# A state-space layer with three following layers: silu and softplus as single ScalarE functions, and one of four product tiles on GpSimd in sixteen steps

## The chip, the cores and the metric

The kernel runs on one core of a Trainium2 chip. Its engines work side by side, each through its own list of instructions in a fixed order: TensorE (PE; its weight loads are listed as PEld), VectorE (DVE), ScalarE (ACT), GpSimd (POOL) and SyncE (SP), which here only starts transfers. Semaphores tie the lists together. The metric is the device time of one execution in microseconds. Three runs of the kernel before took 366.40, 366.54 and 366.56 us; the median is 366.54.

## What is computed

The input x is 2 x 1024 tokens of 128 numbers. Four layers follow each other, each adding to x a function of its normalised value. The first is a selective state-space layer with 256 inner channels (d) and 16 states (n):

```
xr  = layernorm(x) @ in_proj_w + in_proj_b ;  x_in, res = halves of xr
xc  = silu(conv_b + sum over k of x_in[t-3+k] * conv_w[k])
d_raw, B, C = split(xc @ x_proj_w + x_proj_b)
delta = softplus(d_raw @ dt_proj_w + dt_proj_b)
h[t] = exp(delta * A) * h[t-1] + (delta * xc) * B[t]      (for each d and n)
y[t] = sum over n of h[t] * C[t],  plus xc * D_skip
x   += (y * silu(res)) @ out_proj_w + out_proj_b
```

The second and the fourth multiply layernorm(x) with the signs of a weight. The third is a gated layer: it normalises again, takes four products k, u, g_in and g_out, and runs h[t] = sigmoid(k)[t-1] * h[t-1] + u * sigmoid(g_in) * (1 - sigmoid(k)) over the tokens; h * sigmoid(g_out) goes through an output weight. All values are 32-bit floats.

## The kernel before

The 2048 tokens are four chunks of 512 (0 to 3; two chunks are one batch). The scan over tokens is one DVE instruction for 128 channels, one n and 512 tokens, so a chunk takes 16 **steps**, one for each n, of two scans. There are 64 steps in all. In step s:

- ACT makes `bxT` (L657): u = delta * xc, held with tokens on the partitions as `uT`, times the column of B for n, in four tiles of 128x256. Then it makes the decays `dA` (L667), two exp passes over 128x512.
- PE turns `bxT` back into two PSUM banks `bx` (L949).
- DVE scans `dA` and `bx` into `hst` (L919).
- POOL multiplies `hst` by the C row of n, spread over the partitions in `crep`, into `hC` (L475); in steps 61 and 63 DVE does it (L927).
- PE adds the turned `hC` to the banks `yT` (L1121), four steps later.

Each buffer is one of a few in turn: four of `bxT`, three banks of `bx`, six of `dA`, four each of `hst` and `hC`.

Around the steps stand two stages. **Stage 1** of a chunk prepares its scan: xln (normalised x, POOL, L403; for chunk 0 on DVE), its transpose xlnT, the convolution as products xc0 and xc1, the gate products res0 and res1, proj, pj, the two products dt0 and dt1, delta, u, uT, and the columns bT. Silu is there half * (1 + tanh(half)): ACT halves the product (L528 and L544) and takes tanh (L536, L552), DVE multiplies (L756 for xc, L765 for sres). Softplus is relu(z) + ln(1 + exp(-|z|)) with a correction of rounding: ACT takes abs, relu, exp and ln (L578, L579, L584, L587), DVE forms c1 (L780), POOL subtracts and adds (L414, L420), DVE adds (L797). For chunk 0 stage 1 runs in two halves of 256 tokens. **Stage 2** of a chunk takes its y through the rest of the layers: yev, yp, yg, op, x1, ffn1, x2, the normalisation rstd2 (a chain of small POOL operations on 128x4), xs (POOL, L448), base (POOL, L455), its transpose xsT, the gate products (L1050), tgi, tk, tgo, the second scan, wo, x3, ffn2, x4 and the store. For chunk 3 it runs in two halves.

The order on every engine is written out by hand: time is cut into slots, two for each step, and the tables S1_FIRST, S1_EARLY, S1, S2, S2_LATE and S2_DRAIN give for each task of a chunk its slot, counted from the chunk's first step. A slot is no time; it says only between which steps a task stands in the list of its engine. ACT reads functions from table sets; `table_set` (L490) loads another set where the function wanted is in a set other than the last one loaded.

## Time and profile before

| | |
|---|---|
| median of three runs | 366.54 us |
| profiled execution | 364.67 us, span 362.9 us |
| PE busy | 281.8 us (78%), 1672 instructions |
| DVE busy | 271.2 us (75%), 446 |
| ACT busy | 268.7 us (74%), 537 |
| POOL busy | 248.5 us (68%), 211 |
| mean granted TensorE clock | 0.907 of full speed |

The span runs from the first to the last instruction. A busy share is an average over stages that have different limits, so the same numbers are taken again for stretches of the run. Such a line gives the start and end of the stretch, its length, the busy time and count of PE, PEld, DVE, ACT and POOL in this order, the granted clock, the mean share of the transfer engines and GB/s. A timeline gives start and length of an instruction or of several of one kind in a row, its engine, line and operands, and in brackets how long its engine stood idle before it and what ended that. A line of waits names the waiting instruction, the one waited for, the total, the number of times and the longest.

### The profile page before, as it was taken

Reading aid. Unit: us, or ns where it says so; the run is one execution under the profiler, and the core shown is the slowest. Engines: PE = TensorE matmul, PEld = TensorE weight load, DVE = VectorE, ACT = ScalarE, POOL = GpSimd, SP = SyncE. Lnnn points to the kernel's source line nnn. Section 1 sums busy time; section 2 is a strip of 40 time slices with the busy share of each in tenths; the row PEclk is TensorE's granted clock in tenths of the full one; section 3 lists DMA queues with packets and bytes.
Section 4 is the critical chain, followed back from the end, with each engine's and each line's share of the span. In section 5 each row is a group of like instructions: output and inputs, shape, how many; then the busy total and the mean of one; then the engine's idle time right before and its main releaser. Section 6 shows DMA issues by size and latency. Waiting matters only on the chain.

```text
span 362.9 us, 5287 instructions
## 1 busy us (share of the span) xinstructions
PE 281.8 (78%) x1672; PEld 218.8 (60%) x1672; DVE 271.2 (75%) x446; ACT 268.7 (74%) x537; POOL 248.5 (68%) x211
## 2 busy tenths in 40 slices
PE   5976796847996893698997796499685957887594
PEld 5644563637764583685665595487465945667383
DVE  3557588548679587794499889989799995997065
ACT  2168998779999899839999699699985995131140
POOL 2136465459979559899975669999756799618822
PEclk9698698688999898789999989789998999999788
DMA  7306003030022030300230200303202060000101
GB/s 213 101 5 237 1 0 116 2 123 0 4 116 116 2 116 0 126 0 2 116 116 0 101 20 0 123 2 116 116 4 116 2 173 2 0 0 3 29 0 31
DMA packets 8910, 21.27 MB, mean 59 GB/s; under 512 B 1258, under 2 KB 6356, under 8 KB 6836
## 3 DMA queue, kind: packets, MB, share of 16 engines
q1 hardware_dynamic: 8596, 20.16, 15.6%
q10 hardware_dynamic: 288, 0.79, 0.6%
q8 instruction: 14, 0.23, 0.3%
q14 instruction: 12, 0.10, 0.1%
HBM read 19.63 MB, written 1.31 MB: 58 GB/s over the span
## 4 chain that ended last, share of the span: by engine, by line
PE 25%; ACT 17%; DVE 12%; issue 10%; POOL 3%; DVEq 0%; ACTq 0%; POOLq 0%
ACT bxT L657 8%; PE bx L949 7%; ACT dA L667 5%; PE yT L1121 5%; PE side L1050 4%; DVE hst L919 4%; PE side L962 2%; PE side L968 2%; DVE st L728 1%; DVE delta L797 1%; DVE tgi L866 1%; PE bx L1050 1%; PE side L993 1%; POOL rstd L390 1%; DVE yg L819 1%
## 5 line engine op out<-in xcount | busy, mean ns | idle before, releaser
L475 POOL TENSOR_TENSOR hC<-hst,crep 128x1024 f32<-128x1024 f32 x62 | 151.1, 2451 | 59.2 <-DVE hst L919 43.3
L657 ACT ACTIVATE bxT<-uT,bT 128x256 f32<-128x256 f32 x256 | 108.5, 497 | 0.1
L949 PE MATMUL bx<-ident,bxT 128*128 128x128 f32 x512 | 76.2, 294 | 34.4 <-DVE hst L919 18.8
L949 PEld LDWEIGHTS bx<-ident,bxT 128*128 128x128 f32 x512 | 63.6, 151 | 53.3 <-ACT bxT L657 21.2
L919 DVE TENSOR_TENSOR_SCAN hst<-dA,carry,bx 128x512 f32<-128x512 f32 x64 | 77.8, 1263 | 21.1 <-PE bx L949 16.9
L919 DVE TENSOR_TENSOR_SCAN hst<-dA,bx 128x512 f32<-128x512 f32 x64 | 75.2, 1207 | 19.0 <-PE bx L949 12.6
L667 ACT ACTIVATE dA<-delta,aneg 128x512 f32<-128x512 f32 x128 | 84.7, 711 | 0.0
L1121 PE MATMUL yT<-ident,hC 128*128 128x128 f32 x512 | 72.2, 289 | 0.0
L1121 PEld LDWEIGHTS yT<-ident,hC 128*128 128x128 f32 x512 | 63.3, 150 | 7.8 <-issue 6.6
L1050 PE MATMUL side<-xT,wkg 128*128 128x512 f32 (+1 forms) x62 | 28.6, 567 | 2.1 <-ACT xT L602 1.3
L993 PE MATMUL side<-xlnT,wtap 128*128 128x512 f32 (+1 forms) x64 | 28.3, 581 | 0.5 <-ACT xlnT L518 0.5
L383 POOL TENSOR_SCALAR ve<-mv 128x4 f32<-128x4 f32 (+1 forms) x19 | 5.7, 302 | 28.2 <-DVE mv L731 27.9
L390 POOL TENSOR_TENSOR rstd<-ve,halves 128x4 f32<-128x4 f32 (+2 forms) x19 | 21.2, 1117 | 1.6
L602 ACT ACTIVATE xT<-side 128x512 f32<-128x512 f32 (+1 forms) x10 | 5.4, 544 | 19.2 <-PE side L949 19.2
L993 PEld LDWEIGHTS side<-xlnT,wtap 128*128 128x128 f32 x64 | 12.4, 206 | 9.6 <-issue 8.1
L728 DVE BATCH_NORM_STATS2 st<-xt 128x6 f32<-128x128 f32 x64 | 14.2, 281 | 5.2 <-DMA xt<-in_L_attn_a_x_dram 4.7
L414 POOL TENSOR_TENSOR delta<-scc,delta 128x1024 f32<-128x1024 f32 (+1 forms) x4 | 8.7, 2182 | 12.1 <-DVE delta L780 12.0
L1050 PEld LDWEIGHTS side<-xT,wkg 128*128 128x128 f32 x62 | 11.1, 205 | 6.1 <-issue 3.2
L968 PE MATMUL side<-fft,xT 128*128 128x128 f32 x52 | 8.3, 305 | 7.1 <-issue 6.9
L518 ACT ACTIVATE xlnT<-side 128x512 f32<-128x512 f32 (+1 forms) x5 | 2.6, 512 | 15.0 <-PE side L949 14.9
L403 POOL TENSOR_SCALAR xln<-xt,mv,rstd 128x128 f32<-128x128 f32 x12 | 13.2, 1109 | 0.0
L448 POOL TENSOR_SCALAR xs<-xt,mv,sxs 128x128 f32<-128x128 f32 x16 | 12.6, 800 | 0.8 <-PE side L949 0.7
(170 smaller groups left out, 412.4 us busy)
## 6 DMA issues: line engine op xcount, KB each, us to landing
crep<-bc_scr SPq DMA_DIRECT2D x16, 1024.0 KB, 4.5
xt<-in_L_attn_a_x_dram SPq DMA_DIRECT2D x4, 256.0 KB, 3.9
...
```

Source lines behind the costliest of these rows:

```text
L390: nc.gpsimd.tensor_tensor(rstd[i][:, 0:n, j0:j1], ve[i][:, 0:n, j0:j1], halves[:, 0:n, j0:j1], ALU.pow).then_inc(s_rstd[norm_place(i)], 1)
L403: last = nc.gpsimd.tensor_scalar(xln[:, j, :], xt[:, c, j, :], mv[c][:, j, 0:1], rstd[c][:, 0, j:j + 1], ALU.subtract, ALU.mult)
L475: nc.gpsimd.tensor_tensor(hC[:, s % N_HC], hst[:, s % N_H], crep[:, q % N_CREP, s % PER_CREP, :].unsqueeze(1).broadcast_to([128, H, CT]), ...
L657: last = nc.scalar.activation(bxT[:, t % N_BXT, j, :], uT[:, par, j, :], ACT.Copy, scale=bT[:, par, j, n:n + 1])
L667: nc.scalar.activation(dA[:, s % N_DA, h, :], delta[:, par, h, :], ACT.Exp, scale=aneg[:, h, n:n + 1]).then_inc(dA_done, 1)
L728: nc.vector.bn_stats(st[i][:, j, :], src[:, j, :]).then_inc(s_bst[norm_place(i)], 1)
L919: nc.vector.tensor_tensor_scan(out=hst[:, s % N_H, h, :], data0=dA[:, s % N_DA, h, :], data1=src, initial=0.0 if first else carry[:, n, h: ...
L949: last = nc.tensor.transpose(bank[:, j * 128:(j + 1) * 128], src[:, j, :], ident[:, :])
L968: last = nc.tensor.matmul(bank[:, j * D:(j + 1) * D], src[:, j * 128:(j + 1) * 128], fft[:, :], start=True, stop=True)
L993: last = nc.tensor.matmul(bank[:, 0:n], wtap[:, t, h * 128:(h + 1) * 128], xlnT[:, t0 + t:t1 + t], start=(t == 0), stop=(t == KC - 1))
L1050: nc.tensor.matmul(bank[:, 0:t1 - t0], wkg[:, lo:lo + 128], xT[:, t0:t1], start=True, stop=True).then_inc(ready[h], 1)
L1121: last = nc.tensor.matmul(yT[q][:, j * DI + h * 128:j * DI + (h + 1) * 128], hC[:, r % N_HC, h, t:t + 128], ident[:, :], is_transpose=True ...
```

## The change

The slots of all six tables are drawn anew, which the diff shows by two lines. The rest:

- xc, sres and delta are each written by one ACT pass from PSUM, with the functions Silu and Softplus and the bias in the pass. The scratch tiles sca, scc and scd, the DVE and POOL operations of both formulas, and the doubled biases go. Silu, Softplus and exp are in three table sets.
- xln of chunks 1 to 3 and xs are x * scale + shift instead of (x - mean) * scale; POOL makes the shifts in small extra operations.
- In the sixteen steps of POOL_STEPS the fourth tile of `bxT` is made by POOL, three steps ahead in its list (AHEAD), and PE waits for both parts. DVE multiplies by C in steps 46, 56 and 63.
- The loads of A_log and of the ffn weight go from SP's queue to ACT's; exp and sign of them stand earlier on ACT.

```diff
+AHEAD = 3
+POOL_STEPS = (0, 6, 9, 10, 11, 19, 20, 21, 25, 33, 34, 35, 36, 41, 48, 52)
+VECTOR_STEPS = (46, 56, 63)
...
-    stats=-38, rstd=-23, xln=-36, xb=-35, xlnp=-30, xlnT=-29, xc0=-28, xh0=-25, xc1=-27, xh1=-20, res0=-24, xc=-22,
+    stats=-35, rstd=-13, xln=-38, xb=-36, xlnp=-39, xlnT=-26, xc0=-26, sx0=-20, xc1=-22, sx1=-19, res0=-20, sr0=-10,
...
             # GpSimd
+                if 1 <= i < NCH:
+                    pool.wait_ge(s_rstd[0], i + 1)
+                    nc.gpsimd.tensor_tensor(nmr[i][:, :], mv[i][:, :, 0], rstd[i][:, 0, :], ALU.mult).then_inc(s_nmr, 1)
+                    pool.wait_ge(s_nmr, 2 * i - 1)
+                    nc.gpsimd.tensor_scalar(nmr[i][:, :], nmr[i][:, :], -1.0, None, ALU.mult).then_inc(s_nmr, 1)
...
-                        last = nc.gpsimd.tensor_scalar(xln[:, j, :], xt[:, c, j, :], mv[c][:, j, 0:1], rstd[c][:, 0, j:j + 1],
-                                                       ALU.subtract, ALU.mult)
+                        last = nc.gpsimd.tensor_scalar(xln[:, j, :], xt[:, c, j, :], rstd[c][:, 0, j:j + 1],
+                                                       nmr[c][:, j:j + 1], ALU.mult, ALU.add)
...
-                if "soft" in now and p:
-                    pool.wait_ge(s_c1, p + 1)
-                    nc.gpsimd.tensor_tensor(delta[:, c % 2, :, t0:t1], scc[:, :, t0:t1], delta[:, c % 2, :, t0:t1],
-                                            ALU.subtract).then_inc(s_soft, 1)
...
+                    nc.gpsimd.tensor_tensor(nms[:, j0:j1], inrm[:, j0:j1], shift[:, j0:j1], ALU.mult).then_inc(s_nms, 1)
...
-                        nc.gpsimd.tensor_scalar(xs[:, j, :], xt[:, c, j, :], mv[NORM2][:, j, 0:1], sxs[:, j:j + 1],
-                                                ALU.subtract, ALU.mult).then_inc(s_xs, 1)
+                        nc.gpsimd.tensor_scalar(xs[:, j, :], xt[:, c, j, :], sxs[:, j:j + 1], nms[:, j:j + 1],
+                                                ALU.mult, ALU.add).then_inc(s_xs, 1)
...
             def step(s, half):
+                a = s + AHEAD
+                if half == 0 and by_pool(a):
+                    ca, n = a // NS, a % NS
+                    pool.wait_ge(s_uT, 2 * (ca + 1))
+                    pool.wait_ge(s_bT, s1_through(ca))
+                    if a >= N_BXT:
+                        pool.wait_ge(bx_ready, 2 * (a - N_BXT) + 2)
+                    nc.gpsimd.tensor_scalar(bxT[:, a % N_BXT, TJ - 1, :], uT[:, ca % 2, TJ - 1, :],
+                                            bT[:, ca % 2, TJ - 1, n:n + 1], 0.0, ALU.mult, ALU.add).then_inc(bxP_done, 1)
...
             # ScalarE
-                        nc.scalar.activation(sca[:, h, t0:t1], plan["1", p, f"xc{h}"][:, 0:n], ACT.Identity, scale=0.5,
-                                             bias=hcb[:, h:h + 1]).then_inc(s_xh[h], 1)
...
-                            nc.scalar.activation(scd[:, :, t0:t1], sca[:, :, t0:t1], ACT.Tanh).then_inc(s_tx, 1)
...
+                        table_set("silu_and_others")
+                        nc.scalar.activation(xc[:, c % N_XC, h, t0:t1], plan["1", p, f"xc{h}"][:, 0:n], ACT.Silu,
+                                             bias=hcb[:, h:h + 1]).then_inc(s_xc[h], 1)
...
+                        table_set("silu_and_others")
+                        nc.scalar.activation(sres[:, c % N_SRES, h, t0:t1], plan["1", p, f"res{h}"][:, 0:n], ACT.Silu,
+                                             bias=vec[:, R_INR + h:R_INR + h + 1]).then_inc(s_sres[h], 1)
...
-                            nc.scalar.activation(scc[:, h, t0:t1], zp, ACT.Abs, bias=zb)
-                            nc.scalar.activation(sca[:, h, t0:t1], zp, ACT.Relu, bias=zb).then_inc(s_abs[h], 1)
...
+                        table_set("softplus")
+                        nc.scalar.activation(delta[:, par, h, t0:t1], plan["1", p, f"dt{h}"][:, 0:n], ACT.Softplus,
+                                             bias=vec[:, R_DTB + h:R_DTB + h + 1]).then_inc(s_delta[h], 1)
...
-                    for j in range(TJ):
+                    for j in range(TJ - by_pool(s)):
...
+                    table_set("exp_and_others")
                     for h in range(H):
                         nc.scalar.activation(dA[:, s % N_DA, h, :], delta[:, par, h, :], ACT.Exp,
...
             # TensorE
                     pe.wait_ge(bxT_done, t + 1)
+                    if by_pool(t):
+                        pe.wait_ge(bxP_done, pooled(t))
```

How the lists of instructions change is shown at three places. A row is the line in the program, the operation, and what it writes from what.

On ACT, ahead of the first step, from pj of the first half of chunk 0 on. Before:

```order
L558 ACTIVATE pj<-side1,xpb 48x256
L490 ACT_TABLE_LOAD
L576 ACTIVATE scc<-side2,vec 128x256
L576 ACTIVATE scc<-yT0,vec 128x256
L584 ACTIVATE scc<-scc 128x2x256
L558 ACTIVATE pj<-yT1,xpb 48x256
L587 ACTIVATE scd<-scc 128x2x256
L576 ACTIVATE scc<-side0,vec 128x256
L576 ACTIVATE scc<-side1,vec 128x256
```

The same place in the changed kernel:

```order
L553 ACTIVATE pj<-side1,xpb 48x256
L500 ACT_TABLE_LOAD
L567 ACTIVATE delta<-side2,vec 128x256
L553 ACTIVATE pj<-yT0,xpb 48x256
L567 ACTIVATE delta<-side0,vec 128x256
L567 ACTIVATE delta<-yT1,vec 128x256
L567 ACTIVATE delta<-side1,vec 128x256
L500 ACT_TABLE_LOAD
L546 ACTIVATE sres<-side2,vec 128x256
```

Four passes write delta itself where abs, exp and ln wrote scratch, and a second table load stands behind them, ahead of the gates' silu.

On ACT, during the steps of chunk 0, where stage 1 of chunk 1 stands, from pj (before) and from the gates' silu (now) on. Before:

```order
L558 ACTIVATE pj<-side0,xpb 48x512
L667 ACTIVATE dA<-delta,aneg 128x512 x2
L544 ACTIVATE scc<-side1,hrb 128x512
L544 ACTIVATE scc<-side2,hrb 128x512
L552 ACTIVATE scd<-scc 128x1024
L578 ACTIVATE scc<-side1,vec 128x512
L579 ACTIVATE sca<-side1,vec 128x512
L657 ACTIVATE bxT<-uT,bT 128x256 x4
L578 ACTIVATE scc<-side2,vec 128x512
L579 ACTIVATE sca<-side2,vec 128x512
L490 ACT_TABLE_LOAD
L584 ACTIVATE scc<-scc 128x1024
```

The same tasks in the changed kernel:

```order
L500 ACT_TABLE_LOAD
L546 ACTIVATE sres<-side1,vec 128x512
L546 ACTIVATE sres<-side2,vec 128x512
L553 ACTIVATE pj<-side0,xpb 48x512
L639 ACTIVATE bxT<-uT,bT 128x256 x3
L500 ACT_TABLE_LOAD
L651 ACTIVATE dA<-delta,aneg 128x512 x2
L500 ACT_TABLE_LOAD
L567 ACTIVATE delta<-side1,vec 128x512
L522 ACTIVATE xlnT<-ident 128x3
L525 ACTIVATE xlnT<-side2 128x512
```

Three loads stand where one stood: into silu, back to exp for the decays, and into softplus. The bxT here has three tiles instead of four.

On POOL, after the last step, where the two halves of chunk 3 go through rstd2 and xs (ve5, rstd5, inrm and sxs are the halves' second norm, ve6 and rstd6 the third norm of chunk 2). Before, from the third norm of chunk 2 on:

```order
L390 TENSOR_TENSOR rstd6<-ve6,halves 128x4
L383 TENSOR_SCALAR ve5<-mv5 128x2
L386 COPY ve5<-mv5 128x2
L390 TENSOR_TENSOR rstd5<-ve5,halves 128x2x2
L431 TENSOR_TENSOR nrm<-rstd5 128x2
L432 TENSOR_SCALAR grow<-rstd5 128x2
L433 TENSOR_TENSOR mrs<-mv5,rstd5 128x2
L436 TENSOR_SCALAR nrme<-nrm 128x2
L438 TENSOR_SCALAR shift<-mrs 128x2
L440 TENSOR_TENSOR inrm<-nrme,halves 128x2
L442 TENSOR_TENSOR sxs<-inrm,rstd5 128x2
L448 TENSOR_SCALAR xs<-xt,mv5,sxs 128x128 x4
```

In the changed kernel, from the end of the first half's chain on:

```order
L436 TENSOR_TENSOR inrm<-nrme,halves 128x2
L438 TENSOR_TENSOR sxs<-inrm,rstd5 128x2
L440 TENSOR_TENSOR nms<-inrm,shift 128x2
L447 TENSOR_SCALAR xs<-xt,sxs,nms 128x128 x2
L385 TENSOR_SCALAR ve5<-mv5 128x2
L388 COPY ve5<-mv5 128x2
L392 TENSOR_TENSOR rstd5<-ve5,halves 128x2x2
L427 TENSOR_TENSOR nrm<-rstd5 128x2
```

The two tiles xs of the first half stood behind the second half's whole chain, together with the second half's; they now stand ahead of it, and the norm of chunk 2 has moved behind both.

## Rows read from the trace of the kernel before

**Rows 1.** Busy time by stretch; columns: stretch, length, then each engine's busy time

```profile
37.75:109.50 71.75, 58.80 (x309) 42.06 (x310) 49.17 (x56) 65.32 (x129) 48.07 (x24) 0.87 0.12 46
109.50:181.80 72.30, 55.99 (x342) 43.37 (x340) 52.41 (x63) 63.77 (x127) 60.47 (x43) 0.91 0.16 60
181.80:249.70 67.90, 55.22 (x362) 45.17 (x361) 62.75 (x100) 60.70 (x120) 53.61 (x36) 0.92 0.18 64
249.70:303.46 53.76, 39.05 (x280) 32.64 (x278) 48.50 (x72) 48.10 (x102) 41.48 (x36) 0.97 0.20 69
303.46:320.00 16.54, 14.40 (x93) 11.10 (x94) 14.11 (x14) 4.02 (x7) 11.65 (x8) 1.00 0.00 1
```

**Rows 2.** ACT's waits, 37.75 to 303.46: us in total, times, longest

```profile
ACT uT L593 <- PE side L1036: 5.9, 2, 3.0
ACT xlnT L518 <- PE side L949: 4.7, 2, 4.1
ACT scc L578 <- DVE sres L765: 1.4, 1, 1.4
```

**Rows 3.** ACT's groups, 37.75 to 303.46: count | busy, mean ns | idle before

```profile
L490 ACT ACT_TABLE_LOAD x6 | 7.7, 1283 | 0.2
L578 ACT ACTIVATE scc<-side,vec 128x512 f32<-128x512 f32 x6 | 4.1, 686 | 5.2 <-PE side L1027 3.9 <-DVE sres L765 1.4
L536 ACT ACTIVATE scd<-sca 128x1024 f32<-128x1024 f32 x3 | 3.2, 1059 | 0.2
```

**Rows 4.** Timeline of ACT around a table load: start, length, instruction

```profile
133.08 0.69 ACT L579 ACTIVATE sca<-side,vec 128x512 f32<-128x512 f32 x1
133.65 1.72 ACT L657 ACTIVATE bxT<-uT,bT 128x256 f32<-128x256 f32 x4
135.38 1.28 ACT L490 ACT_TABLE_LOAD   x1
136.68 1.06 ACT L584 ACTIVATE scc<-scc 128x1024 f32<-128x1024 f32 x1
```

**Rows 5.** Timeline of POOL and DVE near 149 us

```profile
148.83 2.37 POOL L475 TENSOR_TENSOR hC<-hst,crep 128x1024 f32<-128x1024 f32 x1 [1.33 <-PE yT L1121]
149.28 2.99 DVE L797 TENSOR_TENSOR delta<-delta,scd 128x1024 f32<-128x1024 f32 x1
```

**Rows 6.** POOL's groups over the whole run

```profile
L448 POOL TENSOR_SCALAR xs<-xt,mv,sxs 128x128 f32<-128x128 f32 x16 | 12.6, 800 | 0.8 <-PE side L949 0.7
L455 POOL TENSOR_SCALAR xt<-xt,grow,shift 128x128 f32<-128x128 f32 x16 | 9.0, 582 | 0.0
L464 POOL TENSOR_SCALAR kb<-tk 128x256 f32<-128x256 f32 x4 | 2.0, 494 | 5.7 <-ACT tk L610 5.7
```

**Rows 7.** Timeline before the first step

```profile
19.18 1.89 PE L993 MATMUL side<-xlnT,wtap 128*128 128x256 f32 x8
22.36 1.03 PE L1013 MATMUL side<-xc,xpw 128*48 128x256 f32 x4 [1.29 <-issue]
26.98 0.47 ACT L558 ACTIVATE pj<-yT,xpb 48x256 f32<-48x256 f32 x1 [0.20 <-PE yT L1013]
34.54 0.74 DVE L802 TENSOR_TENSOR u<-delta,xc 128x512 f32<-128x512 f32 x1
37.75 1.70 ACT L657 ACTIVATE bxT<-uT,bT 128x256 f32<-128x256 f32 x4
```

**Rows 8.** Timeline after the last step

```profile
334.07 1.04 POOL L390 TENSOR_TENSOR rstd<-ve,halves 128x4 f32<-128x4 f32 x1
338.84 1.60 POOL L448 TENSOR_SCALAR xs<-xt,mv,sxs 128x128 f32<-128x128 f32 x2
341.15 1.57 POOL L448 TENSOR_SCALAR xs<-xt,mv,sxs 128x128 f32<-128x128 f32 x2 [0.71 <-PE side L949]
343.04 1.92 PE L1050 MATMUL bx<-xT,wkg 128*128 128x256 f32 x4
351.94 0.33 PE L956 MATMUL side<-ident 128*128 128x128 f32 x1
```

232 lines of the change are left out of this document (79 added, 153 removed).

## Prediction

> **What bounds the kernel now.** I read the busy time by stretch first, then ScalarE's (ACT's) own waits, then single instructions. The stretches cut the run at the first bxT (37.75 us), at the first scans of the next three chunks, and at 303.46, where ACT has issued its last decay dA. The reader is to see in [rows 1] that ACT is the fullest engine of the first two chunks (65.32 of 71.75 us, 63.77 of 72.30), that VectorE (DVE) passes it in the third (62.75 of 67.90 against 60.70), and that in the fourth neither is full while DVE and POOL still have work after ACT has stopped. Over the 265.7 us that ACT feeds the scans it is busy 65.32 + 63.77 + 60.70 + 48.10 = 237.9 and waits 27.8. So the feed cannot end sooner than ACT's work allows, and what the change is worth there is ACT's work plus the part of its waits that goes. [rows 2] tell where some of these waits come from: 5.9 us for uT (behind delta and u on DVE), 4.7 for xlnT (behind xln on POOL), 1.4 for sres on DVE. All three chains are shortened by the change.
>
> **ACT's work while it feeds (37.75 to 303.46).** Removed for each of chunks 1 to 3: eight passes over 128x512 and four over 128x1024. [rows 3] show one group of each kind, 0.686 us (six in all; the three groups like it lie within 0.016) and 1.059 us (three in all; the other three groups within 0.017). Neighbours overlap: in [rows 4] the pass at 133.08 lasts 0.69 and the next begins 0.57 later, so a pass takes 0.12 less of the engine than it lasts. 24 x 0.57 + 12 x 0.94 = 25.0 us go. Added: four silu and two softplus per chunk, 18 over 128x512. Neither function is in this trace. The nearest rows are the 0.686 pass, which reads the same PSUM tile with the same kind of bias, and, as the upper end, 1.059; below 0.57 nothing speaks for a gain, since every 128x512 pass from PSUM here lasts about the same. I take 0.57 net: 10.3 us (upper end 16.9). One product tile of sixteen steps goes to POOL: four take 1.72 [rows 4], one fewer saves about 0.42, x 16 = 6.7 us.
>
> What is added beside that is table loads. By the order of instructions 23 stand from the first bxT on, against 6 before: silu, softplus and exp now alternate, seven, eight and eight times in the first three chunks. One lasts 1.283 [rows 3], and [rows 4] show that it starts 0.01 after the pass ahead (133.65 + 1.72 = 135.37) and that the next pass starts 0.02 after its end. Only the overlap of 0.12 is lost besides. 17 x 1.40 = 23.8 us. ACT's work therefore changes by -25.0 + 10.3 - 6.7 + 23.8 = +2.4 us: the shorter formulas are paid back in loads, and nothing is won on ACT's own time.
>
> The Trainium skill, "ScalarE: Activation LUTs", section "What ACT_TABLE_LOAD costs", gives the same load of about 1283 ns but adds a drain of about 1380 to each switch; by it the 17 would cost 45 us (an estimate from that page), 21 more than I count. The six loads here show no such gap.
>
> **ACT's waits.** The DVE operations between ACT's passes and the next product vanish (xc, sres, the two-step softplus remainder, the addition into delta); only u stays. They were dear when POOL ran: the addition at 149.28 lasted 2.99 us beside a POOL multiply that began at 148.83 and took 2.37 [rows 5]. POOL loses its two subtractions and additions per chunk and gets xln as multiply-then-add. The rows for that are xs, 0.800 in the old form, and the base update, 0.582 for the same 128x128 in the new one [rows 6]; I take 0.58. The new POOL tile, 128x256, is bounded by 0.494 (same shape, constants for scalars [rows 6]) and 1.6 (two tiles of the old form); I take 0.6, from the same shape: 16 x 0.6 = 9.6 us, about what the new xln and xs and the removed additions free several times over. PE now waits for that tile too; it is issued three steps ahead, in the POOL queue in front of multiplies that wait for scans, so the wait is normally over. Where a tile of a new chunk waits for uT, the multiply behind it waits as well; that I cover with the range.
>
> I let the three waits of [rows 2] go, 5.9 + 4.7 + 1.4 = 12.0 us, and keep the other 15.8, which are for products that PE makes in its fixed order. The feed then shortens by 12.0 - 2.4 = 9.6 us. Ends: no wait goes (+2.4) or all go (-25.4). DVE's third chunk, where it is the fullest engine, loses a chunk's share of those operations, so it can follow; it takes one multiply by C more than before (three, at other steps), at most the 2.37 that POOL needs for one [rows 5].
>
> The Trainium skill, "SBUF — State Buffer", section "Who interferes with whom", says that a DVE operation with two SBUF inputs and a POOL operation exclude each other for the whole instruction. 2.99 us for the one addition agrees with it; by it the removed operations are worth more to both engines than their quiet length.
>
> **Before the first step (0 to 37.75).** PE ends the convolution of chunk 0 at 19.18 + 1.89 = 21.07 either way, and the projection starts at 22.36 [rows 7], waiting for xc from DVE. Now one silu follows the product directly, and the first half's projection starts with the convolution's end: 1.2 us sooner; I let the second half's pj end 1.5 sooner, 25.9 instead of 27.45. From there to the end of u it took 35.28 - 27.45 = 7.8 us. Now: one product and softplus passes, ending about 28.1, then u (0.74) and its hops, 29.1. ACT then has a load, four silu over 128x256 and two small copies, 3.4 us to 31.5, then two uT, and the first bxT at about 32.7 instead of 37.75: -5.0. The load for exp after it is in the 17. Ends: -2 (each added pass at its upper price and one more wait for uT) and -7 (the silu slip in while u is made). Two loads move from SP's queue to ACT's, one ahead of the weights, which start one issue later; that lies inside the range.
>
> **After the last step (320 to the end).** In [rows 8] the first half's xs (two tiles) starts at 338.84, after the second half's chain of small POOL operations, and the second half's at 341.15, ending at 342.72. POOL now makes the first half's xs before the second half's chain and puts the third norm of chunk 2 behind both. That takes the norm out from between the two (its power alone 1.04, at 334.07; about 1.3 with its first step) and puts two tiles and one small operation in, about 1.2; the second xs then has no wait of 0.71 and lasts 0.4 less, but ffn1 of the first half now stands behind a transpose of the second, about 1 us. I count 1.5. PE makes 16 gate products from 343.04 to 351.94, 0.56 each; three of them now run before the second half is there: 1.7. Together -3.2 (ends 0 and -6). The stretch 303.46 to 320 I leave as it is.
>
> **Sum.** -5.0 - 9.6 - 3.2 = -17.8 us against the profiled execution's own 364.67, whose span is 362.9: 346.9. The median of the runs is 366.54, 1.87 above it, so 348.7.
>
> **Rivals.** (a) ACT's waits stay: they end in PE's order, not in DVE or POOL, and the loads delay pj and softplus as much as the shorter chains help. For it: ACT's work does not shrink. Against it: the three rows of [rows 2]. -5.0 + 2.4 - 3.2 gives 360.7. (b) The relief is larger: with DVE and POOL free of operations that exclude each other, 24 of the 27.8 us go, for the later half of the feed was not ACT's alone [rows 1]. -5.0 - 21.6 - 3.2 gives 336.7. (c) Slower: a switch of tables costs more than its row, because a function that this trace never runs has to be brought in each time. Place: the 17 added loads, on the engine that feeds the scans. From 17.8 / 17 = 1.05 us more per switch it is no longer faster; if a switch costs a second load's time, 17 x 1.28 = 21.8 us, it comes out at 370.5. Against it stand the gaps of 0.01 and 0.02 in [rows 4], for it only that exp, ln and tanh are all that they cover. The drain that the Trainium skill states, named above, is this rival with its own figure, and would give about 370 (an estimate).
>
> **How the numbers follow.** Forecast 0.52, own range 341 to 356; (a) 0.20; (b) 0.16; (c) 0.12. The range 335 to 362 takes in the forecast, (a) and most of (b), and leaves out (c) and a tail of (b). About 0.2% (0.7 us) is what a measurement of this kernel can tell. Forecast, (a) and (b) are faster, 0.88, of which I give 0.03 to no change at the upper edge of (a); (c) is slower, 0.12.
>
> **What would show it.** In the new profile: the first scan near 36 us; ACT's busy time between first bxT and last dA near 240, with 23 loads of 1.28 and no gap behind them; silu and softplus near 0.68 for 128x512; ACT's waits for uT and xlnT nearly gone; POOL's tile near 0.6; the first half's xs well before the second half's chain. Wrong if gaps appear at the loads, if silu or softplus last over 1 us, if PE waits for POOL's tile, or if ACT's waits remain above 25 us.

## The result, and the profile after

The changed kernel takes 335.42 us (median of four runs, 332.35 to 336.66) against 366.55 beside it: a ratio of 0.913 (95% interval 0.906 to 0.920). The forecast was 348.7 with a range from 335 to 362: the sign was right, the gain of 31 us is 13 us more than forecast, and the time lies at the lower edge of the range, below the 341 to 356 that the forecast gave itself. The profiled execution took 335.31 us, its span 333.5.

The busy time by stretch after the change is cut as in [rows 1]: at the four first scans, and at the end of the last scan (columns: stretch, length, then PE, PEld, DVE, ACT and POOL busy with their instructions, clock, DMA share, GB/s).

```profile
34.99:100.07 65.08, 55.93 (x294) 38.66 (x295) 40.64 (x49) 62.80 (x117) 41.63 (x25) 0.87 0.13 50
100.07:166.67 66.60, 54.82 (x344) 41.98 (x342) 46.38 (x58) 66.27 (x125) 53.64 (x46) 0.95 0.17 65
166.67:229.14 62.47, 53.87 (x367) 42.51 (x366) 58.36 (x98) 60.17 (x115) 48.16 (x41) 0.97 0.19 69
229.14:287.02 57.88, 47.18 (x344) 38.30 (x342) 56.08 (x80) 48.57 (x101) 46.95 (x40) 1.00 0.19 65
287.02:333.50 46.48, 34.26 (x213) 27.70 (x211) 30.13 (x83) 11.06 (x26) 24.38 (x49) 0.96 0.04 12
```

In the second chunk ACT is busy 66.27 of 66.60 us: it hardly waits. In the fourth DVE is busy 56.08 of 57.88. Before, neither was so full in these places [rows 1]. The next rows are ACT's waits from the first bxT (31.62) to its last dA (283.40), as in [rows 2] (total, times, longest).

```profile
ACT xT L583 <- PE side L895: 6.4, 2, 4.7
ACT bT L560 <- PE side L967: 2.1, 1, 2.1
ACT xc L539 <- PE side L939: 1.0, 1, 1.0
ACT ysb L604 <- PE yT L1070: 0.9, 1, 0.9
ACT uT L574 <- PE side L983: 0.7, 1, 0.7
```

Of the three rows of [rows 2], 0.7 us for uT is left and nothing of the others; no wait of PE for POOL's tile appears either. The span splits as follows; the "lag" is the time from ACT's last dA to the end of the last scan, the "end" what comes behind that.

| part of the span | before | after | change | forecast |
|---|---|---|---|---|
| to the first bxT | 37.75 | 31.62 | -6.1 | -5.0 |
| feed: first bxT to last dA | 265.7 | 251.8 | -13.9 | -9.6 |
| of it ACT busy | 237.9 | 239.55 | +1.65 | +2.4 |
| of it ACT waiting | 27.8 | 12.2 | -15.6 | -12.0 |
| lag | 13.0 | 3.6 | -9.4 | 0 |
| end | 46.46 | 46.48 | 0 | -3.2 |
| sum | 362.9 | 333.5 | -29.4 | -17.8 |

The timeline of ACT in the third chunk of the changed kernel shows the new functions between their loads, as [rows 4] did for the old ones (start, length, instruction).

```profile
179.35 1.28 ACT L500 ACT_TABLE_LOAD   x1
180.65 0.69 ACT L546 ACTIVATE sres<-side,vec 128x512 f32<-128x512 f32 x1
181.35 1.28 ACT L500 ACT_TABLE_LOAD   x1
182.65 1.33 ACT L651 ACTIVATE dA<-delta,aneg 128x512 f32<-128x512 f32 x2
...
195.53 1.28 ACT L500 ACT_TABLE_LOAD   x1
196.83 1.27 ACT L567 ACTIVATE delta<-side,vec 128x512 f32<-128x512 f32 x2
```

A silu lasts 0.69 us, two softplus in a row 1.27, and each load 1.28 with the next pass 0.02 behind it. 23 such loads stand in the feed, as counted. The groups of POOL over the whole run answer to [rows 6] (count | busy, mean ns | idle before).

```profile
L474 POOL TENSOR_SCALAR bxT<-uT,bT 128x256 f32<-128x256 f32 x16 | 9.0, 565 | 6.6 <-ACT uT L574 6.6
L447 POOL TENSOR_SCALAR xs<-xt,sxs,nms 128x128 f32<-128x128 f32 x16 | 7.0, 447 | 0.9 <-issue 0.9
L410 POOL TENSOR_SCALAR xln<-xt,rstd,nmr 128x128 f32<-128x128 f32 x12 | 6.2, 522 | 0.0
```

The tile is 0.565 (0.6 was taken), xln 0.522 (0.58), and xs 0.447 where it was 0.800.

### The profile page after: what moved, and what is told of

The parts are those of the page before. It is cut to its first block and busy times, and to the rows that moved or that the text cites. A ratio compares the mean times of both kernels' runs of the same rounds, so it can differ in the third digit from the quotient of the medians.

```text
span 333.5 us, 5241 instructions
## 1 busy us (share of the span) xinstructions
PE 273.6 (82%) x1672; PEld 209.1 (63%) x1672; DVE 242.5 (73%) x419; ACT 265.9 (80%) x513; POOL 226.8 (68%) x229
## 5 line engine op out<-in xcount | busy, mean ns | idle before, releaser
L483 POOL TENSOR_TENSOR hC<-hst,crep 128x1024 f32<-128x1024 f32 x61 | 148.0, 2434 | 57.0 <-DVE hst L865 38.8
L639 ACT ACTIVATE bxT<-uT,bT 128x256 f32<-128x256 f32 x240 | 102.1, 498 | 0.0
L895 PE MATMUL bx<-ident,bxT 128*128 128x128 f32 x512 | 72.9, 284 | 20.9 <-ACT bxT L639 13.2
L865 DVE TENSOR_TENSOR_SCAN hst<-dA,carry,bx 128x512 f32<-128x512 f32 x64 | 77.5, 1261 | 15.8 <-PE bx L895 8.9
L895 PEld LDWEIGHTS bx<-ident,bxT 128*128 128x128 f32 x512 | 59.6, 146 | 39.4 <-ACT bxT L639 20.8
L1070 PE MATMUL yT<-ident,hC 128*128 128x128 f32 x512 | 69.8, 282 | 3.1 <-ACT ysb L604 3.1
L1070 PEld LDWEIGHTS yT<-ident,hC 128*128 128x128 f32 x512 | 61.0, 147 | 10.2 <-issue 8.4
L997 PE MATMUL side<-xT,wkg 128*128 128x512 f32 (+1 forms) x62 | 28.2, 564 | 4.5 <-DVE xt L839 2.4
L939 PE MATMUL side<-xlnT,wtap 128*128 128x512 f32 (+1 forms) x64 | 30.3, 615 | 0.9 <-DVE wtap L678 0.8
L385 POOL TENSOR_SCALAR ve<-mv 128x4 f32<-128x4 f32 (+1 forms) x19 | 4.3, 228 | 29.8 <-DVE mv L713 29.3
L939 PEld LDWEIGHTS side<-xlnT,wtap 128*128 128x128 f32 x64 | 13.1, 220 | 11.1 <-issue 8.9
L997 PEld LDWEIGHTS side<-xT,wkg 128*128 128x128 f32 x62 | 10.5, 194 | 10.6 <-issue 8.5
L474 POOL TENSOR_SCALAR bxT<-uT,bT 128x256 f32<-128x256 f32 x16 | 9.0, 565 | 6.6 <-ACT uT L574 6.6
L974 PE MATMUL side<-pj,dtw 16*128 16x512 f32 (+1 forms) x18 | 8.9, 601 | 5.1 <-ACT pj L553 5.1
L454 POOL TENSOR_SCALAR xt<-xt,grow,shift 128x128 f32<-128x128 f32 x16 | 11.3, 719 | 0.0
L902 PE MATMUL side<-ident 128*128 128x128 f32 x70 | 10.0, 308 | 1.6 <-POOL ident L375 1.6
```

Source lines behind the costliest of these rows:

```text
L483: nc.gpsimd.tensor_tensor(hC[:, s % N_HC], hst[:, s % N_H], crep[:, q % N_CREP, s % PER_CREP, :].unsqueeze(1).broadcast_to([128, H, CT]), ...
L639: last = nc.scalar.activation(bxT[:, t % N_BXT, j, :], uT[:, par, j, :], ACT.Copy, scale=bT[:, par, j, n:n + 1])
L865: nc.vector.tensor_tensor_scan(out=hst[:, s % N_H, h, :], data0=dA[:, s % N_DA, h, :], data1=src, initial=0.0 if first else carry[:, n, h: ...
L895: last = nc.tensor.transpose(bank[:, j * 128:(j + 1) * 128], src[:, j, :], ident[:, :])
L902: nc.tensor.transpose(bank[:, 0:128], ident[:, :], ident[:, :])
L939: last = nc.tensor.matmul(bank[:, 0:n], wtap[:, t, h * 128:(h + 1) * 128], xlnT[:, t0 + t:t1 + t], start=(t == 0), stop=(t == KC - 1))
```

## The experiments

Three questions stood: which part of the change carries the 31 us, since ACT's own work did not shrink; what the loads cost; and what closed the lag. The prediction's theory was that shorter chains on DVE and POOL let the waits go; the rival, that the waits are set by the slots, the order in which PE and DVE meet the work. Each expectation names its own theories for its run. All runs are collected first. "Start" to "end" are those of the one profiled run; the start varied between 28.2 and 31.7 us among kernels that issue the same there, and between 35.0 and 37.8 among those of before, so small differences in it mean nothing. The ratio is to the kernel before on the same chip; its interval is 0.5 to 1.2% to either side, so ratios closer than about 0.01 are not told apart by it. The end, too, varies without a cause in the program: nine kernels issue the same there, with the same order (after, e3, e5, e10, e13, e14, e15, e17, e18), and their ends lie from 44.8 to 46.5 us.

| run | time | ratio | start | feed | ACT waits in feed | lag | end |
|---|---|---|---|---|---|---|---|
| before | 366.5 | 1 | 37.8 | 265.7 | 27.8 | 13.0 | 46.5 |
| after | 335.4 | 0.913 | 31.6 | 251.8 | 12.2 | 3.6 | 46.5 |
| e1 DVE's steps old | 338.3 | 0.924 | 30.1 | 254.9 | 15.3 | 7.2 | 44.2 |
| e2 stage 2 slots old | 355.1 | 0.969 | 30.0 | 265.9 | 25.9 | 11.1 | 45.8 |
| e3 no POOL tiles | 337.6 | 0.923 | 30.3 | 256.4 | 10.5 | 3.6 | 45.6 |
| e4 norm 3 earlier | 332.3 | 0.909 | 29.8 | 252.2 | 12.5 | 3.6 | 45.1 |
| e5 no loads | 319.6 | 0.872 | 27.9 | 238.7 | 30.5 | 3.6 | 46.5 |
| e6 xln, xs old form | 337.9 | 0.920 | 30.2 | 252.3 | 12.6 | 3.6 | 49.1 |
| e7 all slots old | 357.9 | 0.974 | 30.8 | 269.4 | 22.9 | 11.1 | 44.8 |
| e8 before, new stage 2 slots | 368.0 | 1.007 | 35.1 | 275.5 | 37.2 | 8.4 | 48.5 |
| e9 8 loads fewer | 335.8 | 0.918 | 30.1 | 253.0 | 23.9 | 3.6 | 44.4 |
| e10 middle slots old | 349.7 | 0.956 | 28.3 | 268.6 | 28.0 | 3.6 | 44.8 |
| e11 drain slots old | 334.1 | 0.913 | 31.7 | 250.5 | 10.7 | 3.6 | 46.2 |
| e12 before, late slots, DVE's steps | 364.2 | 0.998 | 35.0 | 276.3 | 37.6 | 3.6 | 47.8 |
| e13 middle, front old | 343.4 | 0.943 | 30.5 | 262.8 | 22.7 | 3.6 | 44.8 |
| e14 middle, one gate old | 343.4 | 0.942 | 29.9 | 259.4 | 19.5 | 3.6 | 45.7 |
| e15 middle, chunk end old | 336.1 | 0.921 | 29.9 | 254.7 | 15.1 | 3.6 | 46.0 |
| e16 norm 3 earlier, drain old | 332.5 | 0.914 | 30.0 | 251.9 | 11.9 | 3.6 | 45.2 |
| e17 middle, x2 old | 336.3 | 0.918 | 29.9 | 257.5 | 17.0 | 3.6 | 45.7 |
| e18 middle old but for four numbers | 339.2 | 0.928 | 28.2 | 259.2 | 19.3 | 3.6 | 46.2 |

### Which part carries the gain

e1, DVE's multiplies in the two steps of before:

```diff
-VECTOR_STEPS = (46, 56, 63)
+VECTOR_STEPS = (61, 63)
```

> The changed kernel with DVE multiplying by C in steps 61 and 63 as before, instead of 46, 56 and 63. In the changed kernel the last scan ends 3.6 us after ACT's last dA, before it was 13.0 us; this is to find where these 9.4 us came from. Theory A (DVE's step 56 relieves POOL while POOL is busy with the normalisation and xs of chunk 2): the lag after ACT's last dA goes back to 10 us or more, and the time rises by 5 to 9 us, to 340 to 344. Theory B (the slots of stage 2) or theory C (DVE and POOL enter the last chunk with less to do): the lag stays below 6 us and the time within 2 us of 335.4.

e2, the three stage 2 tables (S2 for chunks 0 and 1, S2_LATE for chunk 2, S2_DRAIN for chunk 3) as before:

```diff
 S2 = dict(
-    yev=10, yp=10, yg=10, op=13, x1=14, rstd1=14, x1p=16, x1T=17, ffn1=17, x2=20, rstd2=20, xs=20, base=34, xsp=29,
+    yev=10, yp=12, yg=11, op=14, x1=14, rstd1=14, x1p=15, x1T=19, ffn1=17, x2=18, rstd2=19, xs=20, base=31, xsp=27,
...
 S2_LATE = dict(
-    yev=8, yp=8, yg=7, op=12, x1=14, rstd1=15, x1p=15, x1T=16, ffn1=15, x2=16, rstd2=17, xs=17, base=37, xsp=25,
+    yev=11, yp=9, yg=10, op=13, x1=14, rstd1=15, x1p=15, x1T=20, ffn1=18, x2=18, rstd2=18, xs=18, base=33, xsp=24,
...
 S2_DRAIN = dict(
-    yev=16, yp=13, yg=16, op=19, x1=27, rstd1=22, x1p=23, x1T=28, ffn1=26, x2=32, rstd2=25, xs=26, xsp=44, xsT=33,
+    yev=13, yp=9, yg=19, op=20, x1=22, rstd1=23, x1p=25, x1T=22, ffn1=27, x2=30, rstd2=26, xs=30, xsp=39, xsT=41,
...
```

> The changed kernel with the three slot tables of stage 2 (S2, S2_LATE, S2_DRAIN) as before. Theory B: the lag after ACT's last dA goes back to 10 us or more, and the time rises to 341 to 346. Theories A and C: the lag stays below 6 us. The part after the last scan took 46.5 us in both kernels; the old S2_DRAIN makes it 1 to 3 us shorter if the late norm of chunk 2 costs what the reordering of xs gains, and leaves it at 46.5 if neither matters.

e3, ACT makes every product tile (two waits for POOL's tiles go with them):

```diff
-POOL_STEPS = (0, 6, 9, 10, 11, 19, 20, 21, 25, 33, 34, 35, 36, 41, 48, 52)
+POOL_STEPS = ()
```

> The changed kernel without POOL's product tiles: ACT makes all four in every step (6.4 us more on ACT over the feed, of which 14 of 16 tiles lie in chunks 0 to 2). If ACT's work bounds the feed there: first bxT to last dA goes from 251.8 to 257 or 258, time 340 to 342. Rival (DVE, PE and POOL are as full as ACT, a tile less helps little): less than 2 us, 334 to 337.

e6, xln and xs as subtract-then-multiply:

```diff
-xs[:, j, :], xt[:, c, j, :], sxs[:, j:j + 1], nms[:, j:j + 1], ALU.mult, ALU.add
+xs[:, j, :], xt[:, c, j, :], mv[NORM2][:, j, 0:1], sxs[:, j:j + 1], ALU.subtract, ALU.mult
```

> The changed kernel with xln and xs as subtract-then-multiply again: 8 and 12 instructions of the feed at 0.80 us instead of 0.56 and 0.45, about 6 us of POOL's time. Theory A, POOL waits some 57 us for scans and products in the feed and has room: no more than 1 us slower, 335.4 to 336.5. Rival B, the form of xln is what shortened the chain to xlnT (before, ScalarE waited 4.7 us there): the wait for xlnT returns, about 1 us per chunk, 338 to 340 us.

e7 is e2 with the three stage 1 tables as before too (the names of the removed steps mapped: xh to sx, rh to sr, delta to u); its first new lines are

```diff
 S1 = dict(
-    stats=-43, rstd=-73, xln=-47, xb=-40, xlnp=-45, xlnT=-40, xc0=-38, sx0=-32, xc1=-35, sx1=-32, res0=-32, sr0=-27,
...
+    stats=-41, rstd=-73, xln=-46, xb=-46, xlnp=-39, xlnT=-38, xc0=-38, sx0=-34, xc1=-35, sx1=-31, res0=-32,
...
```

e8 is the other way round: the kernel before with nothing but the three stage 2 tables of the changed one, e2's diff read backwards on it.

> The changed kernel with all six slot tables as before (the names of the removed steps mapped on the new ones): the functions, the forms, the POOL tiles and VectorE's three multiplies, and no slot redrawn. With the stage 2 slots alone put back the time was 355.1. Theory A, the redrawn stage 2 slots carry the gain in the feed and stage 1's add the start: the start is about 3 us later, 357 to 362 us, still faster than before. Theory B, the functions gain nothing without slots, the loads (32 of them in this order) eat what the shorter formulas gave: 364 to 372. Theory C, stage 1's slots hardly matter once the chains are short: 354 to 356.

> The kernel before with nothing but the three stage 2 slot tables of the changed kernel. Theory A, the redrawn slots need the short chains of the new functions: with the long ones VectorE and POOL are not free at those slots, and the time is 362 to 370 us. Rival B, the slots were simply better and would have served the old formulas as well: about 20 us faster than before, 346 to 350 us.

**What follows.** The POOL tiles and DVE's steps are worth a few us each, near what the intervals tell. e1 met none of its theories: the lag comes back by 3.6 us, to 7.2, and not to 10. In e3 ACT works 6.4 us more in the feed (246.0) and the feed grows by 4.7, between its two theories. e6 fits neither theory in place: the form of xln and xs shows nowhere in the feed, and its 2.5 us stand in the end, 49.1 against 46.5 (and 44.8 to 46.5 in the other kernels of that order), where two xs take 1.59 instead of 0.88 us twice. The large piece is the stage 2 slots: without them 20 of the 31 us are gone (0.969 against 0.913), far more than theory B of e2 allowed (341 to 346), and the feed is 265.9, no shorter than before. Yet the slots gain nothing by themselves: e8 is 0.7% slower than before (interval 1.002 to 1.012), with 37 us of ACT's waits. The stage 2 slots alone are worth +2.5 us (e8, ratio 1.007), everything else without them -11 (e2), and both together -31. What in the rest the slots need is not fully shown: e1, e3 and e6 take away DVE's steps, the tiles and the forms one at a time and keep most of the gain, so the functions or the new stage 1 slots remain, and no run has the new stage 2 slots with the new functions on the old stage 1 slots. e7's number lies with its theory A (357 to 362), though not for its reason, a later start: beside e2 it has 6.4 us more of ACT's work, as 32 loads stand in the whole run in place of 27, and the feed is 3.5 us longer.

### Where in the slots

e10 has the middle table alone (S2, chunks 0 and 1) as before, e11 the drain table alone: the first and the third part of e2's diff.

> The changed kernel with the stage 2 slots of chunks 0 and 1 alone as before; the table for chunk 2 (it runs beside the last chunk's scans) and that for chunk 3 stay new. With all three as before the time was 355.1 and the stretch from the last dA to the last scan 11.1 us. Theory A, the table of chunk 2 carries the gain behind the last dA and much of that in the last chunk: the stretch stays at 3.6 us, chunks 1 and 2 are longer by 5 to 10 us together, 340 to 346. Rival B, all of it hangs on the slots in the middle: about 353.

> The changed kernel with the stage 2 slots of chunk 3 alone as before; they act after the last scan, save for a few that come before it. Theory A, they have no part in the feed: feed 252 us and 3.6 us from the last dA to the last scan as in the changed kernel, the end 44 to 49 us in place of 46.5, 333 to 338. Rival B, TensorE's order with the old slots, where chunk 3's first products stand among the last scans', holds back the last scans: the stretch after the last dA is 8 us or more, 340 and more.

The drain slots have no part in it (theory A of e11). The middle table carries 0.956 - 0.913, about 16 us, more than theory A of e10 allowed and less than B's 18, and the lag stays at 3.6. It stands in chunks 1 and 2 (73.0 and 71.2 us from scan to scan against 66.6 and 62.5). Its parts were put back one by one, in this order e13 (front), e14 (one gate), e15 (chunk end) and e17 (x2 alone):

```diff
-yp=10, yg=10, op=13, x1p=16, x1T=17, x2=20, rstd2=20, base=34
+yp=12, yg=11, op=14, x1p=15, x1T=19, x2=18, rstd2=19, base=31
...
-gi1=32, tgi1=35
+gi1=29, tgi1=32
...
-go1=37, tgo1=41, wo=41, rstd3=41, x3T=47
+go1=40, tgo1=43, wo=42, rstd3=43, x3T=46
...
-x2=20, rstd2=20
+x2=18, rstd2=19
```

> The changed kernel with the first twelve stage 2 slots of chunks 0 and 1 (output projection, first and second residual, the second norm, base) as before, all later ones new. With the whole middle table as before the time was 349.7. Theory A, the gate product in front of the convolution's second half is what counts: no more than 2 us slower than the changed kernel, 335 to 338. Rival B, the tiles of PSUM are handed on in the order of slots, and any group put back disturbs the chain: 340 and more.

> The changed kernel with two numbers of the middle table as before: the gate's product gi of the second half at slot 29 (now 32) and its tanh at 32 (now 35). At 29 the product stands in TensorE's order ahead of the convolution's second half, and ScalarE waited 5.5 us there for the convolution in one chunk. Theory A, this carries at least half of the 14 us: 342 to 350. Rival B, it is one of several places: 336 to 341.

> The changed kernel with the last stage 2 slots of chunks 0 and 1 as before (the second gate go, its tanh, the product with w_out, the third norm, x3 turned). They stand at the end of a chunk's 32 slots and beyond, where the next chunk's projection and uT are due. Theory A, uT waits there: 5.0 us of ScalarE's waits were for uT with the whole table as before, 340 to 344. Rival B, no part in it: 335 to 337.

> The changed kernel with x2 and its norm in chunks 0 and 1 at slots 18 and 19 as before (now 20 and 20), nothing else moved; u stands at slot 18, and VectorE then makes x2 and four norm statistics ahead of it. Theory A, this order carries the waits for uT that came back with the whole front group (343.4 us): uT waits 4 us or more, 340 to 345. Rival B, the waits come from the later products x1T and ffn1 in TensorE's order, and x2 alone changes little: 334 to 338.

e18 keeps x2, rstd2, gi1 and tgi1 new and puts the rest of the middle table back:

> The changed kernel with the middle stage 2 table as before but for four numbers, which stay new: x2 and its norm (20, 20) and the second half's gate product and tanh (32, 35). With the whole table old it took 349.7, with all of it new 335.4. Theory A, these two places are most of it: 335 to 340. Rival B, the places only work together with the rest (front products, chunk end): 344 to 350.

e14 is the plainest. The timeline of ACT in e14, in the second chunk, shows the gate's tanh, a load, the first silu and the wait for the second:

```profile
152.91 0.60 ACT L588 ACTIVATE tgi<-side 128x512 f32<-128x512 f32 x1
153.53 1.28 ACT L496 ACT_TABLE_LOAD   x1
154.82 0.69 ACT L535 ACTIVATE xc<-side,hcb 128x512 f32<-128x512 f32 x1
160.91 0.69 ACT L535 ACTIVATE xc<-side,hcb 128x512 f32<-128x512 f32 x1 [5.40 <-PE side L935]
```

PE's convolution of the second half in e14, and then the granted clock in that stretch (the last but two number of the row):

```profile
155.56 5.31 PE L935 MATMUL side<-xlnT,wtap 128*128 128x512 f32 x8 [2.69 <-ACT xc L535]
```

```profile
155.56:160.87 5.31, 5.31 (x10) 2.38 (x11) 0.00 (x0) 0.00 (x0) 2.07 (x2) 0.69 0.02 5
```

The banks of PSUM for such products are dealt out in turn, in the order of slots. With the gate's product ahead of it, the convolution's second half gets a bank that the first silu has yet to read, and that silu stands behind the tanh and a load. PE stands still for 2.69 us; ACT then waits 5.40 for the eight products, and with it DVE and the scans (DVE is busy 0.00 us in that stretch). The same eight products in the changed kernel, and their clock:

```profile
154.12 3.60 PE L939 MATMUL side<-xlnT,wtap 128*128 128x512 f32 x8
```

```profile
154.12:157.72 3.60, 3.60 (x12) 1.63 (x11) 2.47 (x3) 3.58 (x6) 3.60 (x3) 1.00 0.57 180
```

After the standstill they take 1.7 us more, at a mean granted clock of 0.69 of 2.4 GHz, so part of them ran at 1.2. (In e2 and e10 the same eight stand behind the same 2.69 us and take 5.40.) Two numbers of a table are worth 10 us (0.942 against 0.913; 7.6 in the profiled feed): theory A of e14.

The front group (343.4, rival B of e13) works on DVE's queue. The timeline of DVE in e13 and, behind it, of POOL and of ACT there:

```profile
136.53 1.10 DVE L780 SCALAR_TENSOR_TENSOR xt<-side,rstd,xt 128x128 f32<-128x128 f32 x4
137.66 0.87 DVE L706 BATCH_NORM_STATS2 st<-xt 128x6 f32<-128x128 f32 x4
...
138.78 3.17 DVE L742 TENSOR_TENSOR u<-delta,xc 128x1024 f32<-128x1024 f32 x1
```

```profile
138.52 2.35 POOL L479 TENSOR_TENSOR hC<-hst,crep 128x1024 f32<-128x1024 f32 x1
```

```profile
143.22 0.60 ACT L570 ACTIVATE uT<-side 128x512 f32<-128x512 f32 x1 [2.43 <-PE side L979]
```

and the timeline of DVE in the changed kernel:

```profile
136.68 1.24 DVE L746 TENSOR_TENSOR u<-delta,xc 128x1024 f32<-128x1024 f32 x1
...
140.21 1.09 DVE L784 SCALAR_TENSOR_TENSOR xt<-side,rstd,xt 128x128 f32<-128x128 f32 x4
```

With x2 at slot 18, the second residual and its norm stand ahead of u; u then meets a POOL multiply, lasts 3.17 instead of 1.24 us, and ACT waits 2.43 for uT. The kernel before had the same order: the timeline of its DVE, just ahead of [rows 5], begins with a wait for x2's product.

```profile
147.05 1.13 DVE L838 SCALAR_TENSOR_TENSOR xt<-side,rstd,xt 128x128 f32<-128x128 f32 x4 [3.20 <-PE side L968]
...
152.31 1.35 DVE L802 TENSOR_TENSOR u<-delta,xc 128x1024 f32<-128x1024 f32 x1
```

e17 shows that x2 alone is not all of it: uT waits 2.2 us, not the 4 of theory A, the profiled feed (of the slowest of its four runs) is 5.7 us longer, and the time (336.3, rival B's range; ratio 0.906 to 0.931) is not told apart from the changed kernel's. e13's other slots add to it, which of them stays open. e18 gives the other side: four numbers of the table bring two thirds of its 16 us (0.956 to 0.928). That meets theory A of e18. The places do not add up: the front alone costs 0.030, the gate 0.029 and the chunk end 0.008 of the time, 0.067 in all, and the whole table 0.043. e15 is near nothing (rival B).

### What the loads cost

e5 puts tanh for silu and relu for softplus, so that one table serves all; its values are not the reference's.

```diff
-table_set("silu_and_others")
-ACT.Silu
+table_set("exp_and_others")
+ACT.Tanh
...
-table_set("softplus")
-ACT.Softplus
+table_set("exp_and_others")
+ACT.Relu
```

> The changed kernel with silu replaced by tanh and softplus by relu, so that one table serves every function: the 23 loads of the feed, 1.28 us each, are gone, and with them about 30 us of ScalarE's time there. All slots stay as they are, and the values are not those of the reference. Theory A, ScalarE's own work sets the pace of the feed and its waits stay at some 12 us: the feed falls from 252 to about 222 us and the time from 335.4 to about 306. Rival B, the feed is tuned so that ScalarE, VectorE (198 us busy of 252) and the scans' products share the bound, and time taken from one engine comes back as waits on another: the gain is a third or less, 325 to 333 us.

e9 saves 8 of the 23 loads with the same arithmetic, and has the norm of e4:

```diff
-res0=-32, sr0=-27, res1=-28, sr1=-23
+res0=-34, sr0=-32, res1=-33, sr1=-32
...
-rstd3=68
+rstd3=59
```

> The changed kernel with the earlier third norm of chunk 2 (332.3 us by itself) and, for chunks 2 and 3, the gate's two products two and five slots earlier and all four silu of a chunk in one slot: 15 table loads stand in the feed in place of 23, with the same arithmetic. Theory A, a load costs ScalarE 1.28 us and two thirds of what ScalarE saves reach the time (20 of 30 us did when all loads went): 8 x 1.28 x 2/3 = 6.8 us less, about 325.5. Theory B, without its own slots the saving only turns into waits for products: 330 to 333. Theory C, four silu in a row hold back the scans' tiles for 2.8 us and the earlier gate products stand in TensorE's way: 333 to 338.

The feeds of e5 and of e9 by engine (columns as above):

```profile
27.89:266.61 238.72, 207.01 (x1326) 159.14 (x1325) 203.91 (x280) 208.27 (x435) 187.83 (x149) 0.95 0.20 70
```

```profile
30.08:283.03 252.95, 207.43 (x1326) 157.44 (x1325) 198.53 (x280) 229.09 (x450) 188.49 (x149) 0.96 0.19 65
```

ACT's work falls by 239.55 - 208.27 = 31.3 us in e5, 1.36 per load: the duration of its row and what the neighbours overlap, nothing more. (The tanh and relu passes themselves last 0.67 to 0.68 us, the silu and softplus 0.68 to 0.69.) The Trainium skill, "ScalarE: Activation LUTs", section "What ACT_TABLE_LOAD costs", adds a drain of about 1380 ns to each switch; the trace does not agree, as 1.36 us holds the load alone. But the feed falls by only 13.1 us: ACT's waits rise from 12.2 to 30.5. In e9 10.5 us of ACT's work go and the feed stays at 253.0; all of it comes back as waits (23.9, of them 5.6 for the gate products that silu now waits for). e5 lies between its theories, nearer to B; its time falls by 15.8 us, half of what ACT saves, and not by the 20 of 30 that theory A of e9 counted with. e9's time is in C's range (335.8), with B's waits and C's among them: the loads are gone, and ACT waits for products instead. ACT's work does not bound the feed alone; a saving counts where its place has no other wait.

### The lag and the end

e12 is the kernel before with the new S2_LATE and DVE's three steps; e4 is the changed kernel with chunk 2's third norm nine slots earlier (the last two lines), and e16 that with the old drain slots:

```diff
-    return s in (STEPS - 1, STEPS - 3)
+    return s in (46, 56, 63)
 S2_LATE = dict(
-    yev=11, yp=9, yg=10, op=13, x1=14, rstd1=15, x1p=15, x1T=20, ffn1=18, x2=18, rstd2=18, xs=18, base=33, xsp=24,
+    yev=8, yp=8, yg=7, op=12, x1=14, rstd1=15, x1p=15, x1T=16, ffn1=15, x2=16, rstd2=17, xs=17, base=37, xsp=25,
...
-rstd3=68
+rstd3=59
```

> The kernel before with the new stage 2 slots of chunk 2 alone and with VectorE's multiplies in steps 46, 56 and 63; the functions are the old ones. Theory A, the stretch after the last dA (13.0 us before) was set by POOL's queue and by slots, not by the functions: it falls to 4 to 6 us and the time to 355 to 361, if the last chunk itself is no longer. Rival B, as with all the new stage 2 slots (368.0), what is won behind the last dA is lost ahead of it, since the old chains are not done at these slots: 364 to 370.

> The changed kernel with one slot changed: the third norm of chunk 2 (rstd3 in S2_LATE) stands on POOL between the first half's xs and the second half's chain, instead of behind both. In the changed kernel DVE waits 7.3 us for it with x4 of chunk 2, and PE then 2.4 us for that x4, before the gate products of the last chunk can go on. If that wait is on the path: about 1 to 2 us less after the last scan (2.4 won, about 1.2 given back, since the second half's chain starts later), 333 to 334.5. Rival (the second half's xs decides the end anyway): no gain or up to 1.2 us more.

> The changed kernel with the third norm of chunk 2 nine slots earlier, ahead of both xs in POOL's queue, and the slots of chunk 3's stage 2 as before. Each alone gave an end of 45.2 and 46.2 us after the last scan against 46.5, and 332.3 and 334.1 us in time. Theory A, the end is bound by chunk 3's own chain of products, norms and gates, whatever stands in POOL's queue: end 44.5 to 46.5 us, 331 to 334. Rival B, with the norm out of the way the first half's xs start the gates early and the 3 us of the forecast come: end 43.5 us or less, 330 or less.

The lag is a matter of PE's order and of POOL's queue. In the kernel before, PE at the last steps (timeline, start and length; in brackets the idle time):

```profile
298.59 0.30 PE L949 MATMUL side<-ident,xs 128*128 128x128 f32 x1 [0.94 <-POOL xs L448]
...
300.83 0.33 PE L949 MATMUL side<-ident,xs 128*128 128x128 f32 x1 [0.45 <-POOL xs L448]
...
303.99 1.98 PE L1050 MATMUL side<-xT,wkg 128*128 128x512 f32 x4 [1.08 <-ACT xT L602]
```

and DVE beside it:

```profile
301.73 2.45 DVE L919 TENSOR_TENSOR_SCAN hst<-dA,carry,bx 128x512 f32<-128x512 f32 x2 [2.15 <-PE bx L949]
...
306.54 2.45 DVE L919 TENSOR_TENSOR_SCAN hst<-dA,carry,bx 128x512 f32<-128x512 f32 x2 [2.36 <-PE bx L949]
309.03 2.10 DVE L927 TENSOR_TENSOR hC<-hst,crep 128x1024 f32<-128x1024 f32 x1
```

PE turns chunk 2's xs one by one as POOL makes them and then waits for xT to make four gate products; the scans' bx stand behind both, and DVE waits 2.15 and 2.36 us. The same stretch of DVE in the changed kernel:

```profile
268.04 1.22 DVE L873 TENSOR_TENSOR hC<-hst,crep 128x1024 f32<-128x1024 f32 x1
269.19 11.82 DVE L865 TENSOR_TENSOR_SCAN hst<-dA,carry,bx 128x512 f32<-128x512 f32 x10
...
281.37 2.45 DVE L865 TENSOR_TENSOR_SCAN hst<-dA,carry,bx 128x512 f32<-128x512 f32 x2 [0.36 <-PE bx L895]
```

Ten scans follow one another. In the kernel before, DVE's own multiply of step 61 (309.03) stands among the last scans besides. The old late slots bring the lag back to 11.1 us (e2, with all three tables old; the other two alone leave it at 3.6 in e10 and e11), DVE's old steps to 7.2 (e1), and the new ones of both close it in the old kernel: 3.6 in e12. Theory A of e12 was right on the lag and rival B on the time, for its feed is 10.6 us longer and the time (364.2) in the interval no different from before.

The end of the changed kernel, POOL and then DVE (timeline):

```profile
306.73 0.88 POOL L447 TENSOR_SCALAR xs<-xt,sxs,nms 128x128 f32<-128x128 f32 x2 [0.17 <-issue]
...
311.79 0.88 POOL L447 TENSOR_SCALAR xs<-xt,sxs,nms 128x128 f32<-128x128 f32 x2 [0.17 <-issue]
...
313.08 1.03 POOL L392 TENSOR_TENSOR rstd<-ve,halves 128x4 f32<-128x4 f32 x1
```

```profile
314.14 1.12 DVE L839 SCALAR_TENSOR_TENSOR xt<-side,rstd,xt 128x128 f32<-128x128 f32 x4 [7.26 <-POOL rstd L392]
```

The first xs come 19.7 us after the last scan (22.4 before), but chunk 2's third norm is now last in POOL's queue, its x4 on DVE waits 7.26 us for it, and PE stands 2.36 us for that x4 among the gate products. The second half's xs end 25.6 us after the last scan (26.3 before), and the last gate product 35.9 (35.6 before). With the norm earlier (e4) PE's wait for x4 is gone, but the second half's xs start 2.2 us later, and the end is 45.1; it is 45.2 in e16 (its theory A). Both lie within the 44.8 to 46.5 of the kernels that keep the norm late, so what the norm costs is not shown. In time e4 and e16 are 332.3 and 332.5, and their ratios, 0.909 and 0.914, do not set them apart from 0.913.

Part of what the ends vary by is the clock. PE's four gate products behind the 2.36 us, in the changed kernel and then in e13, which waits as long there:

```profile
315.41 1.57 PE L997 MATMUL side<-xT,wkg 128*128 128x256 f32 x4 [2.36 <-DVE xt L839]
```

```profile
325.31 1.10 PE L993 MATMUL side<-xT,wkg 128*128 128x256 f32 x4 [2.36 <-DVE xt L835]
```

From the first to the last gate product the mean granted clock is 0.86 in the changed kernel and 1.00 in e13; the stretch lasts 11.8 and 10.1 us, and the ends are 46.5 and 44.8.

## Why the prediction was right and wrong

**ACT's work: right.** The forecast was +2.4, the measured +1.65, by its terms: 23 loads at 1.28 us with nothing behind them, silu and softplus at the price of the 0.686 pass, the tile at 0.565. Rival (c), a dearer switch, did not come; e5 prices it at 1.36.

**The start: right.** It is -6.1 against -5.0, within what starts vary from run to run, and the places on the way agree: the second half's pj ends at 25.46 (25.9 forecast), u at 28.65 (29.1), the first bxT starts at 31.62 (32.7).

**ACT's waits: right in sign, 3.6 us short, and by a reason that is only half of it.** The step said that uT, xlnT and scc stop waiting because the chains behind them are shorter. With the short chains and the old slots (e2, e10) the waits are 26 and 28 us, as before: the wait for xlnT is gone, but uT still waits 5.0 us in e10 and the convolution 5.7. These two fall to 1.3 us when the order puts the convolution ahead of a gate and u ahead of x2 (e18). The new stage 2 order on the old chains and the old stage 1 slots is slower (e8). The step counted the chains and left out the order: it kept the 15.8 us of waits for products "in its fixed order", though the change redraws that order.

**The stretch behind ACT's last dA, "I leave as it is": wrong, the largest miss, 9.4 us.** [rows 1] had it in view: DVE busy 14.11 of 16.54 us and POOL 11.65, with ACT idle. The step took this as work that has to follow, and put it at nothing without a reason. Some of it was scans that waited behind xs and gates in PE's order, and the slots that moved these (S2_LATE, with DVE's step 56) are in the diff.

**The end: wrong.** The forecast was -3.2, the measured 0 in the profiled run, and -1.7 at the most in the kernels that end alike. The xs of the first half came earlier as forecast. Of the 1.5 us for the second half's xs 0.6 came. The 1.7 us of gate products that run early were lost again: PE then stood 2.36 us for x4, which waited for the moved third norm, and the products after that ran at a lower clock. That wait was not followed in the forecast; what it costs the end is not shown (e4).

**The rivals.** (a), 360.7 with waits that stay in PE's order, is near the kernel without new stage 2 slots (e2 355.1, e7 357.9). (b) gave 336.7, nearest to the time, by 24 us of ACT's waits that go; 15.6 did, and the lag made up the rest, so it came close by luck. The rule of the Trainium skill, "SBUF — State Buffer", section "Who interferes with whom", that DVE with two SBUF inputs and POOL shut each other out, agrees with u in e13: 3.17 us beside a POOL multiply, 1.24 in the changed kernel, where POOL's four xln beside it take 2.69 instead of 1.73.
